# Graph network kernel: groups of 17 edge tiles in place of 16, with one-product message sums, three chunk banks, float16 turns and a moved start

## What was changed

- Groups have 17 tiles: 48 groups in place of 51. The window's place follows (66 nodes a group, one less after each 16 groups). The extra rows of slots number 74 in place of 79. A source block has 12 regular batches and one extra, 13 in place of 14: 325 batches with 1274 tiles in place of 350 with 1354.
- A message's two float16 halves are added with one product of 128 columns in place of two of 64; VectorE adds the halves at the end of a block.
- The turned source picks have one PSUM bank in place of two; the chunks have three in place of two. ScalarE copies the source picks ahead of the silu.
- In the dealing loop VectorE makes 10 of the 17 rank columns (8 of 16 before), with a two-input instruction on float16 in place of the one-input one on int16.
- In the layers the product's halves are turned as two float16 parts (ScalarE makes the high one, VectorE the low one) in place of one float32 copy.
- At the start ScalarE copies the turned features and node products and makes the high halves; the bias enters by a 65th row of the product; the last rows of `x` are loaded ahead of the edge lists.

```diff
--- before.py
+++ after.py
@@ -29,21 +29,26 @@
-G = 16
+G = 17
 NG = -(-T // G)
...
 W = 96
-STEP = 62
-BEFORE = 16
+STEP = 66
+SPELL = 16
+BEFORE = 15
 SLOTS = NJ + 2
-NEXT_FROM = 58
+NEXT_FROM = 53
 SEEN = BEFORE + NP
...
+def first_node(g):
+    return STEP * g - g // SPELL
 def over_blocks(g):
-    first = STEP * g // P
-    return [first, first + 1] if STEP * g % P >= NEXT_FROM else [first]
+    first = first_node(g) // P
+    return [first, first + 1] if first_node(g) % P >= NEXT_FROM else [first]
@@ -60,10 +65,10 @@
     for g0 in range(0, NG, BT):
-        out.append([(g, g, True) for g in range(g0, min(NG, g0 + BT))])
-        if over and over[-1][0] < g0 + BT:
+        if over and (g0 + BT >= NG or over[-1][0] < g0):
             out.append(over)
             over = []
+        out.append([(g, g, True) for g in range(g0, min(NG, g0 + BT))])
     return out
@@ -121,6 +126,9 @@
 ACC = [0, 1, 2, 0, 1, 2, 3]
+CHUNK_BANK = (1, 5, 6)
+LAST_AT = 2 * C
 TURN = [4, 5, 6, 4, 5, 6, 7]
@@ -136,7 +144,7 @@
-BY_DVE = 8
+BY_DVE = 10
 DEEP = 3
@@ -349,10 +358,10 @@
             sp.dma_start(z_acc[:, 0:NJ - 1, :], x_d[0:N - TOP, :].rearrange("(j p) c -> p j c", p=P)).then_inc(x_loaded, 16)
+            sp.wait_ge(pads_ready, 2)
+            sp.dma_start(z_acc[0:TOP, NJ - 1, :], x_d[N - TOP:N, :]).then_inc(x_loaded, 16)
             for dram, tile in ((src_d, src_row_i), (dst_d, dst_row_i), (ew_d, w_row)):
                 sp.dma_start(tile[0:TQ], dram[0:FULL].rearrange("(a q p) -> q a p", q=TQ, p=P)).then_inc(edges_loaded, 16)
-            sp.wait_ge(pads_ready, 2)
-            sp.dma_start(z_acc[0:TOP, NJ - 1, :], x_d[N - TOP:N, :]).then_inc(x_loaded, 16)
             for n, dram in enumerate((src_d, dst_d, ew_d)):
@@ -597,6 +606,20 @@
+            for c in range(NC):
+                d0, nb = c * CHUNK, BLOCKS[c]
+                act.wait_ge(h0_turned, c + 1)
+                nc.scalar.activation(h0t[0:C, d0:d0 + nb * P], ps[4 + c % 2][0:C, 0:nb * P], ACT.Copy).then_inc(h0t_copied, 1)
+            for c in range(NC):
+                j0, nb = c * BPC, BLOCKS[c]
+                act.wait_ge(pq_made, c + 1)
+                nc.scalar.activation(pq[:, j0:j0 + nb, :], ps[6 + c % 2][:, 0:nb * 2 * C].rearrange("p (j c) -> p j c", c=2 * C),
+                                     ACT.Copy).then_inc(pq_copied, 1)
+            act.wait_ge(pq_copied, NC)
+            nc.scalar.activation(q16[:, :, 0:C], pq[:, :, C:2 * C], ACT.Copy, scale=UP).then_inc(pq_high, 1)
+            nc.scalar.activation(p_block[:, :, 0:C], pq[:, :, 0:C], ACT.Copy, scale=UP).then_inc(pq_high, 1)
             act.wait_ge(tables_ready, 1)
@@ -642,14 +665,15 @@
                     nt = len(BATCHES[n][1])
+                    act.wait_ge(turned_ready, n + 1)
+                    if n >= DEEP:
+                        act.wait_ge(batch_added, n - DEEP + 1)
+                    nc.scalar.activation(edge_src[n % DEEP][:, 0:nt, :], ps[0][:, 0:nt * P].rearrange("p (t b) -> p t b", b=P),
+                                         ACT.Copy).then_inc(src_out, 1)
                     act.wait_ge(pre_ready, n + 1)
...
                     nc.scalar.activation(msg[n % DEEP][:, 0:nt * C], ps[4][:, 0:nt * C], ACT.Silu, scale=1.0 / UP).then_inc(msg_done, 1)
-                    if n >= DEEP:
-                        act.wait_ge(batch_added, n - DEEP + 1)
-                    nc.scalar.activation(edge_src[n % DEEP][:, 0:nt, :], ps[n % 2][:, 0:nt * P].rearrange("p (t b) -> p t b", b=P),
-                                         ACT.Copy).then_inc(src_out, 1)
                 for a, c in DONE_AT.get(n - 3, ()):
@@ -659,6 +683,12 @@
             act.sem_inc(bank_free, NC)
+            def high_half(k, c, b):
+                nd = CHUNKS[c][1]
+                act.wait_ge(product_ready, k + 1)
+                nc.scalar.activation(turn_hi[b][:, 0:nd], ps[ACC[c]][:, 0:nd], ACT.Copy, scale=A_HI).then_inc(turn_hi_ready, 1)
@@ -669,14 +699,14 @@
-                act.wait_ge(product_ready, k + 1)
-                nc.scalar.activation(halves_sb[b][:, 0:nd], ps[ACC[c]][:, 0:nd], ACT.Copy,
-                                     scale=UNSCALE).then_inc(bank_free, 1)
+                if c < NC - 1:
+                    high_half(k, c, b)
                 act.wait_ge(turned, k + 1)
...
                 nc.scalar.activation(n_tanh[b][0:r, 0:BLOCKS[c]], n_eps[b][0:r, 0:BLOCKS[c]], ACT.Tanh).then_inc(tanh_ready, 1)
+                if c == NC - 2:
+                    high_half(k + 1, NC - 1, 1 - b)
@@ -746,6 +776,8 @@
             link(nc.vector.tensor_tensor(fold[:], fold[:], fold_b, ALU.add))
+            nc.vector.tensor_scalar(fold_h[:, 0, :], fold[:], UNSCALE / A_HI, None, ALU.mult)
+            link(nc.vector.tensor_scalar(fold_h[:, 1, :], fold[:], UNSCALE, None, ALU.mult))
             dve.sem_inc(ident_ready, 1)
@@ -770,31 +802,16 @@
             link(nc.vector.tensor_tensor(bias, bn[:, 1, :], bias, ALU.subtract))
+            nc.vector.memset(h0t[C:C + 1, :], 1.0)
+            nc.vector.memset(w_fold[C:C + 1, C:2 * C], 0.0)
+            nc.vector.tensor_copy(w_fold[C:C + 1, 0:C], bias[C:C + 1]).then_inc(w_folded, 1)
             dve.wait_ge(w_turned, 1)
...
-            for c in range(NC):
-                d0, nb = c * CHUNK, BLOCKS[c]
-                dve.wait_ge(h0_turned, c + 1)
-                nc.vector.tensor_copy(h0t[0:C, d0:d0 + nb * P], ps[4 + c % 2][0:C, 0:nb * P]).then_inc(h0t_copied, 1)
-            for c in range(NC):
-                j0, nb = c * BPC, BLOCKS[c]
-                dve.wait_ge(pq_made, c + 1)
-                got = ps[6 + c % 2][:, 0:nb * 2 * C].rearrange("p (j c) -> p j c", c=2 * C)
-                nc.vector.tensor_tensor(pq[:, j0:j0 + nb, 0:C], got[:, :, 0:C],
-                                        bias.unsqueeze(1).to_broadcast([P, nb, C]), ALU.add)
-                link(nc.vector.tensor_copy(pq[:, j0:j0 + nb, C:2 * C], got[:, :, C:2 * C]))
-                dve.sem_inc(pq_copied, 1)
-            link(nc.vector.tensor_scalar(q16[:, :, 0:C], pq[:, :, C:2 * C], UP, None, ALU.mult))
-            link(nc.vector.scalar_tensor_tensor(out=q16[:, :, C:2 * C], in0=pq[:, :, C:2 * C], scalar=UP,
-                                                in1=q16[:, :, 0:C], op0=ALU.mult, op1=ALU.subtract))
-            dve.sem_inc(pq_ready, 1)
-            link(nc.vector.tensor_scalar(p_block[:, :, 0:C], pq[:, :, 0:C], UP, None, ALU.mult))
-            link(nc.vector.scalar_tensor_tensor(out=p_block[:, :, C:2 * C], in0=pq[:, :, 0:C], scalar=UP,
-                                                in1=p_block[:, :, 0:C], op0=ALU.mult, op1=ALU.subtract))
@@ -827,6 +844,14 @@
+            dve.wait_ge(pq_high, 1)
+            nc.vector.scalar_tensor_tensor(out=q16[:, :, C:2 * C], in0=pq[:, :, C:2 * C], scalar=UP,
+                                           in1=q16[:, :, 0:C], op0=ALU.mult, op1=ALU.subtract).then_inc(pq_ready, 1)
+            dve.wait_ge(pq_high, 2)
+            link(nc.vector.scalar_tensor_tensor(out=p_block[:, :, C:2 * C], in0=pq[:, :, 0:C], scalar=UP,
+                                                in1=p_block[:, :, 0:C], op0=ALU.mult, op1=ALU.subtract))
             nc.vector.tensor_scalar(before_h, iota_sq, 0.0, None, ALU.is_gt)
@@ -838,7 +863,8 @@
                 for t in range(t0, t1):
-                    last = nc.vector.tensor_scalar(is_rank[g % 2][:, t, :], iota16, rank_x[g % 2][:, t:t + 1], None, ALU.is_equal)
+                    last = nc.vector.scalar_tensor_tensor(out=is_rank[g % 2][:, t, :], in0=iota_h, scalar=rank_x[g % 2][:, t:t + 1],
+                                                          in1=ones, op0=ALU.is_equal, op1=ALU.mult)
                 last.then_inc(rank_dve_ready, 1)
@@ -924,6 +950,9 @@
                                                        op0=ALU.mult, op1=ALU.add).then_inc(sums_out, 1)
+                        dve.wait_ge(sums_out, 2 * a + 1)
+                        nc.vector.scalar_tensor_tensor(out=z_acc[:, a, :], in0=ps[7][:, C:2 * C], scalar=keep, in1=z_acc[:, a, :],
+                                                       op0=ALU.mult, op1=ALU.add).then_inc(sums_out, 1)
                 if n < NB:
@@ -955,6 +984,14 @@
+            def low_half(k, c, b):
+                nd = CHUNKS[c][1]
+                dve.wait_ge(turn_hi_ready, k + 1)
+                nc.vector.scalar_tensor_tensor(out=turn_lo[b][:, 0:nd], in0=turn_hi[b][:, 0:nd], scalar=-1.0 / A_HI,
+                                               in1=ps[ACC[c]][:, 0:nd], op0=ALU.mult, op1=ALU.add).then_inc(bank_free, 1)
             base1 = done[0]
@@ -978,12 +1015,16 @@
+                if c < NC - 1:
+                    low_half(k, c, b)
                 dve.wait_ge(squared, k + 1)
...
                 nc.vector.tensor_scalar(n_e, n_t, NORM_EPS, None, ALU.add).then_inc(eps_ready, 1)
+                if c == NC - 2:
+                    low_half(k + 1, NC - 1, 1 - b)
@@ -1046,7 +1087,7 @@
                     last = nc.tensor.matmul(ps[6 + c % 2][:, u * 2 * C:(u + 1) * 2 * C],
```

(56 more changed lines are left out.)

## The program it belongs to

```python
h = relu(layernorm(x))
# first layer: one message for each edge, summed over row = src
x_i, x_j = h[src], h[dst]
m = concatenate((x_i, x_j - x_i), axis=1) @ W.T
inv = gamma * rsqrt(var + 1e-5)
m = silu(m * inv + (beta - mean * inv))
x = x + segment_sum(m, src, 3125)
# second layer: ten products with the sparse matrix
H = relu(layernorm(x))
Z = mw[0] * H
for l in range(1, 11):
    H = segment_sum(edge_weight[:, None] * H[src], dst, 3125)
    n = norm(H, axis=1)
    H = H / (n + 1e-8) * tanh(n + 1e-8)
    Z = Z + mw[l] * H
return x + Z
```

## Baseline

| | |
|---|---|
| median of 3 runs | 1801.78 us (1799.32 to 1805.05) |
| profiled execution | 1802.28 us |
| its span in the profile | 1800.7 us |
| TensorE busy | 1523.3 us (85%) |
| VectorE busy | 1078.4 us (60%) |
| ScalarE busy | 676.6 us (38%) |
| GpSimd busy | 489.2 us (27%) |
| DMA | 391.58 MB, mean 217 GB/s |
| mean granted TensorE clock | 0.982 |

### Profiler output for the unedited kernel

One profiled execution on the slowest core, in us unless ns is written; L12 is line 12 of the kernel. 1 busy time (PEld: TensorE's weight loads), 2 busy tenths in 40 slices (PEclk: granted clock), 3 DMA queues, 4 the chain that ended last, 5 costly groups with the idle time before them and its releaser, 6 DMA issues.

```text
span 1800.7 us, 52182 instructions
## 1 busy us (share of the span) xinstructions
PE 1523.3 (85%) x20920; PEld 1085.4 (60%) x20920; DVE 1078.4 (60%) x3166; ACT 676.6 (38%) x1798; POOL 489.2 (27%) x913
## 2 busy tenths in 40 slices
PE   1376666588889889888998677999999999999996
PEld 1365555588888888888888633454554545545553
DVE  5799999566676676667766732443434434434334
ACT  0088888355555555555555400111111111111111
POOL 0055555255555555555555400000000000000000
PEclk9999999699999999999999989999999999999998
DMA  2300000454554554654644299988888888898884
GB/s 49 68 18 6 5 5 6 161 226 154 201 201 157 222 195 155 233 186 164 231 170 177 88 419 423 362 317 341 326 332 318 328 337 315 325 338 318 334 320 166
DMA packets 84884, 391.58 MB, mean 217 GB/s; under 512 B 31023, under 2 KB 34352, under 8 KB 53680
## 3 DMA queue, kind: packets, MB, share of 16 engines
q1 hardware_dynamic: 84656, 388.50, 57.4%
HBM read 344.53 MB, written 43.95 MB: 216 GB/s over the span
## 4 chain that ended last, share of the span: by engine, by line
PE 62%; DVE 16%; issue 9%; ACT 8%; DMA 4%; SPq 1%; ACTq 0%; POOL 0%; DVEq 0%; POOLq 0%
PE bank L1187 35%; PE bank L1136 4%; DVE arena L841 4%; DVE arena L900 4%; ACT arena L651 4%; ACT arena L636 3%; PE bank L1157 3%; DMA arena<-adjacency 3%; PE bank L1095 3%; PE bank L1134 3%; PE bank L1125 3%; PE bank L1096 2%; PE bank L1105 2%; PE bank L1140 2%; PE bank L1102 2%
## 5 line engine op out<-in xcount | busy, mean ns | idle before, releaser
L1187 PE MATMUL bank<-arena,hh_all 128*128 128x512 f16 (+1 forms) x3500 | 682.3, 353 | 33.1 <-ACTq L661 19.9
L1187 PEld LDWEIGHTS bank<-arena,hh_all 128*128 128x128 f16 x3500 | 308.2, 99 | 384.2 <-ACTq L661 20.2
L1136 PE MATMUL bank<-arena 128*128 128x96 f16 (+13 forms) x3190 | 266.8, 200 | 0.0
L982 DVE TENSOR_REDUCE n_sq<-square 128x4 f32<-128x256 f32 (+1 forms) x70 | 27.3, 390 | 393.1 <-ACT square L677 392.3
L648 ACT ACTIVATE arena<-bank 128x256 f32<-128x256 f32 (+1 forms) x350 | 132.1, 378 | 327.1 <-PE bank L1105 327.1
L936 DVE TENSOR_TENSOR arena<-bank,arena 128x384 f32<-128x384 f32 (+1 forms) x350 | 188.9, 540 | 96.8 <-PE bank L1096 96.2
L1125 PE MATMUL bank<-arena 128*128 128x64 f16 x2708 | 244.1, 192 | 0.4 <-POOL arena L577 0.3
L577 POOL TENSOR_TENSOR arena<-arena 128x256 f16<-128x256 f32 (+1 forms) x350 | 221.6, 633 | 27.9
L575 POOL CAST arena<-arena 128x256 f16<-128x256 f32 (+1 forms) x350 | 137.7, 393 | 317.6 <-ACT arena L648 312.3
L914 DVE TENSOR_SCALAR arena<-arena 128x1024 f16<-128x1024 f16 (+1 forms) x350 | 212.5, 607 | 10.9 <-DMA arena<-slot_rows 10.9
L1136 PEld LDWEIGHTS bank<-arena 128*128 128x128 f16 x3190 | 202.8, 97 | 18.0 <-issue 0.3
(11 more groups left out here) (174 smaller groups left out, 2451.1 us busy)
## 6 DMA issues: line engine op xcount, KB each, us to landing
arena<-adjacency SPq DMA_DIRECT2D x192, 1280.0 KB, 7.2
arena<-slot_rows SPq DMA_DIRECT2D x38, 1728.0 KB, 9.8
adjacency<-arena SPq DMA_DIRECT2D x25, 1536.0 KB, 5.9
arena<-slot_rows SPq DMA_DIRECT2D x10, 1760.0 KB, 11.8
arena<-slot_rows SPq DMA_DIRECT2D x2, 1696.0 KB, 9.2
slot_rows<-arena SPq DMA_DIRECT2D x79, 0.5 KB
arena<-q_halves SPq DMA_DIRECT2D x50, 24.0 KB, 1.8
p_rows<-hh_all SPq DMA_DIRECT2D x1, 800.0 KB, 5.3
```

The source lines that it names most:

```text
L1136: last = nc.tensor.matmul(bank, edges, edge_dst[n % DEEP][:, u, w0:w0 + wide, 1 - h], start=False, stop=False)
L1187: last = nc.tensor.matmul(ps[ACC[c]][:, 0:nd], hh[r0 % 2][part][:, j, :], a[:, part, :], start=(j == 0 and part == 0), stop=(j == NJ - 1 a ...
```

## Expected

VectorE was taken to bind the dealing loop, TensorE the edge loop; at the start VectorE worked 56.6 of 90 us. Savings of 15 (start) + 37 (dealing) + 95 (edge loop) + 27 (layers) = 174 us gave 1628 us, range 1580 to 1685.

## Timing with the edit

The edit saved 5.7% of the run time.

The changed kernel takes 1699.52 us (median of 4 runs, 1696.59 to 1700.17) against 1802.12 us before: a ratio of 0.943, 95% interval 0.941 to 0.945. It is faster, as forecast, but 71 us above the predicted 1628 us and above the range's end of 1685 us.

A forecast was written before the change was run, and what follows sets the result against it.

The forecast's parts named there:

- the edge loop: Edge loop, TensorE busy 611.7 of 682 us: fewer tiles, a third chunk bank and fewer batches were to save 95 us.
- the start: Start, first 90 us: copies and two conversions go to ScalarE and run beside the table arithmetic, 15 us off.
- the layers: Layers: eight float16 products (0.34 us) replace the 1.00 us float32 turn; less an added VectorE hop, 27 us off.
- dealing 37 us shorter: Dealing loop: a group falls to about 3.8 us, 3.9 us with handovers; 41 us off, of which 37 us counted.
- the rank columns' new form: Dealing loop, VectorE: the two-input form runs at some 0.2 us a column; ten cost about 2.1 us, where eight cost 2.9.
- the fewer tiles: Edge loop: tiles fall from 1354 to 1274, 5.9% of TensorE's 611.7 us busy time, 36 us off.
- a third chunk bank and fewer handovers: Edge loop: the third bank removes most of the 49.4 us drain wait, batches fall from 350 to 325; 59 us for both.
- joining the message products: Edge loop: joining the two message products saves little, since the streamed columns stay.
- The strongest way to slower: Edge loop: with one pick bank TensorE waits for ScalarE's copy each batch, adding 230 us, about 1860 us; slower 0.03.

## Afterwards

### Why the prediction was wrong

**The main cause.** The change makes the kernel 103 us faster because the edge loop loses 109 us, the start 28 us and the layers 23 us; a dealing loop that is 54 us longer takes part of it back. The forecast was 1628 us, and 1699.52 us were measured. It held dealing 37 us shorter, and this one term is a miss of 91 us, more than the whole miss of 71 us; the edge loop and the start, which gained 26 us more than forecast, hide a part of it.

**The step that failed: the rank columns' new form.** In the dealing loop VectorE compares each tile's ranks with the slot numbers, one instruction of 128 columns a tile (a rank column), and the first of them stalled beside GpSimd's multiply. The forecast took ten columns in the new two-input form at some 0.2 us each, the pace of undisturbed ones; so it put the stall at nothing, without a reason, and a group at 3.9 us. Measured, a group took 5.92 us (4.48 us before). The stall stayed: the first column lasted 1.73 us beside the 1.62-us multiply, in place of 0.34 us. And a column took 0.26 us from start to start, not 0.2 us: 1.4 us and 10 x 0.06 = 0.6 us, together the 2.0 us between 3.9 and 5.9 us.

What held the column is shown, not argued. With the constant ones of its second input in PSUM, and nothing else changed, five columns beside the multiply took 1.37 us, as five without it; a group took 4.40 us and the kernel 1629.98 us, 69.5 us less. So here a VectorE instruction with both its inputs in SBUF doesn't get on while GpSimd's multiply, which reads SBUF, runs. The Trainium skill says so on the page "SBUF — State Buffer", in the section "SBUF: two separate sides": VectorE and GpSimd share one pair of ports as an exclusive lock, and VectorE needs the pair for two SBUF inputs, against a GpSimd instruction that reads SBUF, as well as in its 2-port modes. The trace agrees for the two inputs, with 1.73 against 0.34 us; in which mode the old form ran, no run shows. I had taken the stall for one of the old instruction alone. The kernel before already had a sign against that: GpSimd's short multiply took 0.51 us beside a VectorE instruction with two SBUF inputs (L849), and 0.25 us in one of the last groups, where that one isn't issued:

```profile
200.28 0.57 DVE L849 TENSOR_TENSOR arena<-arena 128x400 f16<-128x400 f32 x1
...
200.44 0.51 POOL L449 TENSOR_TENSOR arena<-arena 128x32 f32<-128x32 f32 x1 [1.88 <-DVE arena L878]
...
312.71 0.25 POOL L449 TENSOR_TENSOR arena<-arena 128x32 f32<-128x32 f32 x1 [1.88 <-DVE arena L878]
```

**What the new form and the two more columns cost.** With the old one-input form put back the kernel took 1655.2 us, 44 us less; its columns followed each other in 0.16 us, and the stall was about as long (1.64 us at most). With eight columns in that form it took 1639.43 us. So in this loop the new form costs 44 us, the two columns about 16 us (one run), and groups of 17 cost nothing: with these two undone, the dealing stage took 243.4 us against 250.5 us before the change. With groups of 16 and everything else changed a dealing group still took 5.77 us. The kernel before had the stall as well, so beside it the loop is longer by the slower columns (47 us of the stage) and the two more (14 us), less 7 us for the wider groups; the forecast missed because it counted the stall away and the columns too fast. That the kernel with the ones in PSUM comes to the forecast's time is in part chance: its dealing stage of 232.0 us is 18 us above the forecast's, and the larger gains elsewhere make up for that.

**The edge loop: about the right size, one reason incomplete.** The forecast took 36 us for the fewer tiles and 59 us for a third chunk bank and fewer handovers; the loop lost 109 us. The tiles are right: with groups of 16 the loop took 611.0 us, 36 us more than with 17. The wait for the drained bank did go, from 49.4 us to nothing, but not by the third bank alone: with two chunk banks the kernel took 1709.13 us, only 10 us more, and that wait was 5.1 us. What brings the drain early is ScalarE's new order, the copy of the source picks ahead of the silu. With two chunk banks and the old order, with its two pick banks, the kernel took 1745.14 us, 36 us more than with the new order, and the wait was 20.5 us. I had read it only as a want of banks, though ScalarE's high half starts the drain, and that stood in line behind silu and copy. What the third bank would have saved with the old order, no run shows, so this reason was incomplete, and it isn't refuted. About 24 us of the loop's gain were not assigned by a run. That joining the message products saves little was right: a tile's sums take 0.15 us in both kernels.

**The strongest way to slower** was that TensorE would wait for ScalarE's copy in each batch, since the picks have one bank. 230 us were priced for it. In the changed kernel the next turn (L1137), which needs the bank, shows no wait for the copy at all; the trace puts 6.0 us at the beginnings of 17 source blocks down to it, and TensorE was busy for 560 of 576 us. The copy, begun as soon as the picks are turned, is hidden behind the batch's other products.

**The layers and the start.** The forecast said 27 us less in the layers (its terms, 35 us less nine times 0.7 us, make nearer 29): 23 us were measured, with a layer at 69.3 to 69.6 us in place of 72.3 us. A turn holds TensorE for 0.23 us in place of 0.84 us (from its first product to the next chunk's, 1270.24 to 1271.08 us before; the forecast's 1.00 us runs on beside that chunk's first products), and the wait for VectorE's low half ahead of the sixth chunk's turn is 0.70 us, as forecast. The start lost 28 us where 15 us were taken for ScalarE's copies beside the table arithmetic; the earlier load of the last rows was not counted. VectorE's first reduction, which waits for that load, began at 6.89 us, against 18.82 us before: 12 us, nearly all of the 13 us that were missed. The two parts of the start were not run apart.

### What to carry to other kernels

Before a VectorE instruction is replaced because it stalls beside GpSimd, ask what the new one reads: two inputs in SBUF stalled here as the old one-input form did, while the same instruction with its constant operand in PSUM ran through, for 69.5 us. When an engine's wait for a drained bank shows in a trace, follow the drain back to its first instruction: here, with two banks, an engine's order was worth 36 us, and a third bank after it 10 us. A loop that one engine fills has to be costed in that engine's own issue distance, with ten columns at 0.26 us counted as 2.6 us, before work is moved to it.

### What was not expected of the hardware

A single VectorE instruction of 0.34 us can be 1.73 us long in the trace without any wait being shown: it begins, and ends 0.14 us after GpSimd's instruction. The chain of waits then shows "issue" (a stretch in which no wait is visible) or the other engine; the gap between an instruction's median and maximum length (339 and 1761 ns) is what gives it away. GpSimd was held in turn: its multiply of 128x34 in the changed kernel took 0.54 us at the median, where VectorE had just begun an instruction with two SBUF inputs, and 0.25 us in the last two groups, which have none of these. The second input's place in PSUM cost the column nothing: 343 ns at the median against 339 ns.
